# Expert and router biases folded into shifted weights, with the front of the scan reordered

**Trace summary.** One profiled execution on the slowest core, in us unless ns is written; L12 is line 12 of the kernel. 1 busy time (PEld: TensorE's weight loads), 2 busy tenths in 40 slices (PEclk: granted clock), 3 DMA queues, 4 the chain that ended last, 5 costly groups with the idle time before them and its releaser, 6 DMA issues. The chain is left out here.

```text
span 236.1 us, 3614 instructions; the slowest of 8 cores (232.8 to 236.1 us)
## 1 busy us (share of the span) xinstructions
PE 195.4 (83%) x1222; PEld 128.0 (54%) x1222; DVE 178.8 (76%) x413; ACT 115.8 (49%) x217; POOL 90.3 (38%) x134
## 2 busy tenths in 40 slices
PE   7489999875558397799898997879888999998981
PEld 6368776432213153434257654754777998964640
DVE  1249489999999989999889874847999756476442
ACT  8113599996359740762123453439852224424240
POOL 6234007754635443646529451302069400102111
PEclk9759999999965769999999999999999999999998
DMA  4849647302200120200000000000012121000000
GB/s 112 248 123 294 200 188 203 104 10 83 64 25 25 64 92 1 71 17 0 0 3 0 0 1 0 4 0 0 3 14 27 15 23 21 3 0 0 3 22 22
DMA packets 18588, 12.31 MB, mean 52 GB/s; under 512 B 11910, under 2 KB 17034, under 8 KB 18570
## 3 DMA queue, kind: packets, MB, share of 16 engines
q1 hardware_dynamic: 18570, 12.08, 18.2%
HBM read 11.25 MB, written 0.29 MB: 49 GB/s over the span
## 5 line engine op out<-in xcount | busy, mean ns | idle before, releaser
L931 POOL TENSOR_TENSOR shared_region<-shared_region,m_c_sb 128x512 f32<-128x512 f32 x31 | 39.3, 1267 | 17.4 <-DVE shared_region L1378 17.4
L1056 PE MATMUL m_yps<-shared_region,ident 128*128 128x512 f32 x64 | 37.6, 674 | 3.9 <-DVE m_g L1388 3.5
L1227 ACT ACTIVATE shared_region<-m_delta,m_a_neg 128x256 f32<-128x256 f32 x64 | 27.5, 496 | 9.4 <-DVE shared_region L1378 6.9
L1056 PEld LDWEIGHTS m_yps<-shared_region,ident 128*128 128x128 f32 x64 | 13.7, 218 | 8.4 <-issue 5.0
L1046 PE MATMUL m_Bps<-m_bc,m_sel 96*128 96x512 bf16 x22 | 9.3, 428 | 9.5 <-DVE shared_region L1378 9.5
L674 DVE SCALAR_TENSOR_TENSOR f_acc<-f_s,f_gate,f_acc 128x256 f32<-128x256 f32 x30 | 15.0, 500 | 2.5 <-ACT f_s L543 1.5
L543 ACT ACTIVATE f_s<-m_front,scale_back 128x512 f32<-128x512 f32 x12 | 8.2, 687 | 17.0 <-PE m_front L494 17.0
L1378 DVE TENSOR_TENSOR_SCAN shared_region<-shared_region,m_carry,m_Bps 128x256 f32<-128x256 f32 x22 | 15.8, 740 | 0.9
L1367 DVE TENSOR_TENSOR m_Bps<-m_u,m_Bps 128x512 f32<-128x512 f32 x22 | 14.9, 676 | 0.0
L1378 DVE TENSOR_TENSOR_SCAN shared_region<-shared_region,m_Bps 128x256 f32<-128x256 f32 x22 | 14.1, 673 | 0.8
L927 POOL COPY m_carry<-shared_region 128x2 f32<-128x2 f32 x16 | 3.0, 185 | 30.2 <-DVE shared_region L1378 30.2
(11 more groups left out here) (405 smaller groups left out, 506.3 us busy)
## 6 DMA issues: line engine op xcount, KB each, us to landing
m_c_sb<-m_c_rows SPq DMA_DIRECT2D x8, 512.0 KB, 3.8
split_whole<-in_L_ffn_expert_w SPq DMA_DIRECT2D x8, 256.0 KB, 8.0
s_w_in<-in_L_attn_b_W_in SPq DMA_DIRECT2D x2, 656.0 KB, 7.6
m_w_conv<-in_L_attn_a_conv_w SPq DMA_DIRECT2D x1, 1024.0 KB, 9.2
x_res<-in_L_attn_a_x SPq DMA_DIRECT2D x2, 256.0 KB, 7.5
m_w_in<-in_L_attn_a_in_proj_w SPq DMA_DIRECT2D x1, 512.0 KB, 6.6
s_w_out<-in_L_attn_b_W_out SPq DMA_DIRECT2D x1, 512.0 KB, 7.2
shared_region<-s_y SPq DMA_DIRECT2D x32, 16.0 KB, 1.9
```

What stands on the lines that cost most here:

```text
L931: nc.gpsimd.tensor_tensor(hc[:, step % NHC], hs[:, step % NHS], bc_mid(c_sb[:, quad % 2, n % NCQ, :], KD), ALU.mult).then_inc(s_hc, 1)
L1056: nc.tensor.matmul(yps[:].rearrange("p k t -> p (k t)"), ident[:], hc[:, step % NHC].rearrange("p k t -> p (k t)"), start=(n == 0), stop=( ...
L1227: ins = nc.scalar.activation(dA[:, step % NDA, m, :], delta[:, h, m, :], ACT.Exp, scale=a_neg[:, m, n:n + 1])
```

**Timings so far.**

| what | value |
|---|---|
| time, median of 3 runs | 240.09 us (239.27 to 241.12) |
| the profiled execution's own time | 238.19 us |
| span of its slowest core | 236.1 us |
| spans of the 8 cores | 232.8 to 236.1 us |
| mean granted TensorE clock | 0.935 to 0.951 of full speed |
| busy: TensorE, weight loads | 195.4 us (83%), 128.0 us (54%) |
| busy: VectorE, ScalarE, GpSimd | 178.8 us (76%), 115.8 us (49%), 90.3 us (38%) |

**Reference program.**

```python
z = _layernorm(x)                       # no gain, no offset: the features of z sum to zero
logits = z @ router_w + router_b        # (tokens, 8)
full_w = softmax over the top two of logits, zero elsewhere
h = z @ expert_w[e] + expert_b[e]       # (tokens, 256) for each e
combined = sum over e of full_w[:, e] * silu(h[e])
out = combined @ proj_w + proj_b
y = z + out
return norm_w * (y / sqrt(mean(y * y) + EPS))
```

**Modification.** The seventh matmul of each expert pair and the third of the router are gone. For each expert a row c = (W[0] + W[128] - b) / 2 is taken from all rows of W, and z is taken with 1 added in features 0 and 128. As the features of z sum to zero, z @ (W - c) = z @ W, and the two ones add b. The router is treated alike. The row c is made by eight small matmuls, which spread it over the partitions (rows W[0], W[128] and b against a selector); ScalarE takes it to SBUF, and GpSimd subtracts it, with four subtractions of 128 x 1024. The projection's bias is still split and added by a matmul; GpSimd now splits it. Beside that the front is reordered: the z half of in_proj is loaded and computed later, half 1 is turned after the whole convolution of half 0, W_in is squared by VectorE ahead of the scan's inputs, and ScalarE does hT of half 1, the table loads and SiLU of z at other places.

```diff
-class FfnBiases:
+class ProjBias:
...
     def load(self, sp):
-        w, E = self.w, self.E
-        sp.wait_ge(self.cleared, 1)
-        sp.dma_start(self.whole[0:E, 0], w["expert_b"]).then_inc(self.loaded, 16)
-        sp.dma_start(self.whole[E:E + 1, 0], w["proj_b"].unsqueeze(0)).then_inc(self.loaded, 16)
-        sp.dma_start(self.whole[E + 1:E + 2, 0, 0:E], w["router_b"].unsqueeze(0)).then_inc(self.loaded, 16)
-    def take_parts(self, dve):
+        sp.dma_start(self.whole[:, 0], self.w["proj_b"].unsqueeze(0)).then_inc(self.loaded, 16)
...
+class BiasShift:
...
+        self.rows = region[0:3 * E, 0:D]
+        self.selector = region[0:3 * E, first_rows[0]:first_rows[0] + E * P].rearrange("r (e p) -> r e p", p=P)
+        self.shift = region[:, first_rows[1]:first_rows[1] + E * D].rearrange("p (j n) -> p j n", n=EB * D)
+        self.columns = ctx.enter_context(nc.sbuf_tensor("shift_columns", [3 * E, E], F32))
...
+    def load(self, act):
+        w, E = self.weights.w, self.E
+        act.dma_start(self.rows[0:KD * E], w["expert_w"].rearrange("e (k p) n -> p (e k) n", p=P)[0]).then_inc(self.s_rows, 16)
+        act.dma_start(self.rows[KD * E:], w["expert_b"]).then_inc(self.s_rows, 16)
+    def load_router(self, sp):
+        w, router = self.weights.w, self.weights.router
+        for i, row in enumerate((w["router_w"][0], w["router_w"][P], w["router_b"])):
+            sp.dma_start(self.router_rows[:, i], row.partition_broadcast(P)).then_inc(router, 16)
+    def select(self, chain, ident, sem):
+        nc, n = self.nc, 3 * self.E
+        pairs = ident[0:n, 0:KD * self.E].rearrange("r (e k) -> r k e", k=KD)
+        chain.link(nc.gpsimd.tensor_tensor(self.columns[:], pairs[:, 0], pairs[:, 1], ALU.add))
+        nc.gpsimd.tensor_tensor(self.columns[:], self.columns[:], ident[0:n, KD * self.E:n], ALU.subtract).then_inc(sem, 1)
+    def spread_selector(self, act, sem):
+        self.nc.scalar.activation(self.selector, bc_last(self.columns[:], P), ACT.Copy, scale=0.5).then_inc(sem, 1)
+    def spread(self, pe, e, bank):
+        if e == 0:
+            pe.wait_ge(self.s_rows, 32)
+        at = e % self.weights.EB * D
+        return self.nc.tensor.matmul(bank[:, at:at + D], self.selector[:, e, :], self.rows, start=True, stop=True)
+    def take(self, act, j, bank):
+        self.nc.scalar.activation(self.shift[:, j], bank, ACT.Copy).then_inc(self.s_taken, 1)
+    def subtract(self, pool, j, whole):
+        pool.wait_ge(self.s_taken, self.NJ)
+        pool.wait_ge(self.weights.whole[j // 2], 16 * 2 * KD)
+        own = whole[:, j].rearrange("p k e n -> p k (e n)")
+        self.nc.gpsimd.tensor_tensor(own, own, bc_mid(self.shift[:, j], KD), ALU.subtract).then_inc(self.s_shifted, 1)
...
+    def shift_router(self, pool, chain, minus_half):
+        nc, rows, total, w_r = self.nc, self.router_rows, self.router_sum, self.weights.w_r
+        pool.wait_ge(self.weights.router, 64)
+        chain.link(nc.gpsimd.tensor_tensor(total[:], rows[:, 0], rows[:, 1], ALU.add))
+        chain.link(nc.gpsimd.tensor_tensor(total[:], total[:], rows[:, 2], ALU.subtract))
+        chain.link(nc.gpsimd.tensor_tensor(total[:], total[:], minus_half.to_broadcast([P, self.E]), ALU.mult))
+        nc.gpsimd.tensor_tensor(w_r[:], w_r[:], bc_mid(total[:], KD), ALU.add).then_inc(self.weights.router, 1)
...
+    def load_ssd(self, sp):
         for k in range(KD):
...
+    def load_experts(self, sp):
...
+        act.wait_ge(self.shift.s_shifted, j + 1)
         self.nc.scalar.activation(self.weights.parts[:, j, 0].rearrange("p k n -> p (k n)"),
                                   self.whole[:, j].rearrange("p k e n -> p (k e n)"), ACT.Square,
                                   accum_out=self.squares[:, j:j + 1]).then_inc(self.s_sq, 1)
...
-        self.nc.vector.tensor_scalar(self.scale.bias_up[:], self.ones[0:96], self.up_all[0:96, 0:1], None, ALU.mult)
...
         nc.gpsimd.affine_select(out=self.before[:], in_=self.before[:], compare_op=ALU.is_gt, fill=0.0, base=0,
                                 pattern=[[1, E], [-1, E]], channel_multiplier=0).then_inc(self.s_const, 1)
...
-            pe.wait_ge(self.weights.router, 16)
+            pe.wait_ge(self.s_const, 9)
+            pe.wait_ge(self.weights.router, 65)
         for q in range(i % 2, i % 2 + n):
             rps = self.logits[:, q, :]
             for k in range(KD):
-                nc.tensor.matmul(rps, self.zT[:, q, k, :], self.weights.w_r[:, k, :], start=(k == 0), stop=False)
-            mm = nc.tensor.matmul(rps, self.ones[:], self.bias.parts[:, self.bias.RB:], start=False, stop=True)
+                mm = nc.tensor.matmul(rps, self.zT[:, q, k, :], self.weights.w_r[:, k, :], start=(k == 0),
+                                      stop=(k == KD - 1))
...
-                nc.tensor.matmul(hps, z_part[:, q, k, :], self.weights.parts[:, j, w_part, k, :],
-                                 start=(k == 0 and z_part is self.zh and w_part == 0), stop=False)
-        cols = slice(self.EB * D * j, self.EB * D * (j + 1))
-        nc.tensor.matmul(hps, self.scale.bias_up[:], self.bias.parts[:, cols], start=False, stop=True).then_inc(self.s_h, 1)
+                mm = nc.tensor.matmul(hps, z_part[:, q, k, :], self.weights.parts[:, j, w_part, k, :],
+                                      start=(k == 0 and z_part is self.zh and w_part == 0),
+                                      stop=(k == KD - 1 and z_part is self.zl))
+        mm.then_inc(self.s_h, 1)
...
             pe.wait_ge(self.weights.proj, 16)
+            pe.wait_ge(self.bias.placed, 48)
         for k in range(KD):
             nc.tensor.matmul(self.ops, self.cT[:, q, k, :], self.weights.w_p[:, k, :], start=(k == 0), stop=False)
-        nc.tensor.matmul(self.ops, self.ones[:], self.bias.parts[:, self.bias.PB:self.bias.RB], start=False,
+        nc.tensor.matmul(self.ops, self.ones[:], self.bias.parts[:], start=False,
                          stop=True).then_inc(self.s_o, 1)
...
-        nc.scalar.activation(self.zT[:, at], self.turned[:, at], ACT.Copy).then_inc(self.s_zT, n)
+        if i == 0:
+            act.wait_ge(self.s_const, 9)
+        nc.scalar.activation(self.zh[:, at], self.turned[:, at], ACT.Identity, scale=self.scale.Z_UP, bias=self.first_up[:])
+        nc.scalar.activation(self.zT[:, at], self.turned[:, at], ACT.Identity, bias=self.ident[:, 0:1]).then_inc(self.s_zT, n)
...
     HT, XC, CV, Z, DBC, DT = range(6)
...
+        bias.whole = g[0:1]
+        front_banks = ({HT: front[0][:], XC: front[1][:], CV: front[0][:], Z: spare[:],
                         DBC: front[0][:], DT: front[1][:]},
                        {HT: Bps[:, 1].rearrange("p i t -> p (i t)"), XC: mix_bank[:],
                         CV: turn_bank[:], Z: front[1][:], DBC: front[0][:], DT: front[1][:]})
-        order = [(0, HT), (0, XC), (1, HT), (0, CV), (0, DBC), (0, Z), (0, DT), (1, XC), (1, CV), (1, Z), (1, DBC), (1, DT)]
+        order = [(SH, 0), (SH, 1), (0, HT), (SH, 2), (0, XC), (SH, 3), (0, CV), (1, HT), (0, DBC), (0, DT), (1, XC), (0, Z), (1, CV), (1, Z), (1, DBC), (1, DT)]
+        def shift_bank(j):
+            return (Bps[:, 0].rearrange("p i t -> p (i t)"), mix_bank[:], yps[:].rearrange("p k t -> p (k t)"), spare[:])[j]
...
             sp.dma_start(w_conv[:], w["conv_w"].rearrange("j (k p) n -> p j k n", p=P)).then_inc(s_wc, 16)
             sp.dma_start(x_res[:, TB:NT, :], xv[:, TB:NT]).then_inc(s_x[1], 16)
-            column(conv_b, w["conv_b"], s_wc)
+            column(conv_b, w["conv_b"], s_wd)
             rows(w_xp, w["x_proj_w"], s_wd)
             sp.dma_start(w_dt[:], w["dt_proj_w"]).then_inc(s_wd, 16)
             column(dt_b, w["dt_proj_b"], s_wd)
+            sp.dma_start(w_in[:, :, D:], halves[:, :, D:]).then_inc(split.s_ssd, 16)
+            split.load_ssd(sp)
             rows(a_log, w["A_log"], s_wa)
             column(d_skip, w["D"], s_wa)
             sp.dma_start(keep[:], keep_dram.partition_broadcast(P)).then_inc(s_keep, 16)
             bias.load(sp)
...
+            shift.load_router(sp)
             bias.place(sp)
...
             skip_diagonals()
             ffn.constants(pool)
+            bias.take_parts(pool)
+            for j in range(split.NJ):
+                shift.subtract(pool, j, split.whole)
+            pool.wait_ge(shift.s_shifted, split.NJ)
...
                     split.take_root(pool)
+                if n == 12:
...
-                    pe.wait_ge(s_wi, 16)
+                    pe.wait_ge(*(s_wi, 16) if use == XC else (split.s_ssd, 16 * (KD + 1)))
...
-                    pe.wait_ge(*(s_g, 1) if h else (s_sz, 1))
+                    wait_if(pe, s_g, h)
...
                 pe.wait_ge(s_bc3, 1)
                 split.add_up(pe, front[0])
+            def spread_shift(first, last):
+                if first == 0:
+                    pe.wait_ge(s_sel, 1)
+                for e in range(first, last):
+                    mm = shift.spread(pe, e, shift_bank(e // ffn.EB))
```

(115 more changed lines are left out.)

74 lines of the change are left out of this document (25 added, 49 removed).

**Estimate beforehand.** It took TensorE to bound the first FFN's last stretch, VectorE to pace the scan, and chains of waits to bound the last FFN. Savings 1.3 + 0.7 + 0.8 + 0.5 = 3.3 us, from 240.1 to 236.8 us; range 233.2 to 240.0.

**After the run.** Change in run time: +2.2%.

| | before | changed |
|---|---|---|
| median time | 240.24 us (4 runs) | 244.67 us (4 runs, 244.02 to 247.23) |
| ratio | 1 | 1.0218, 95% interval 1.0175 to 1.026 |
| profiled execution's own time | 238.19 us | 244.96 us |
| span of the slowest core | 236.1 us | 243.2 us |
| TensorE, VectorE busy | 195.4, 178.8 us | 201.6, 181.2 us |

The account below looks back on a forecast made before the run.

Parts of the forecast that it names:

- The added GpSimd work was free, as it filled a gap: Ahead of the scan: four GpSimd subtractions of about 2.5 us each fill its gap from 21.5 to 36 us, hardly delaying read-outs.
- The way to the other side: Expert weights: subtractions wait for late weights, ScalarE's squares stand, decays starve VectorE, read-outs begin 5 us late; about 241.5 us.
- the small chance of 0.12: Whole kernel: chance given to slower by over 1%, beside 0.58 for faster by over 1% and 0.30 for within 1%.
- Bias matmuls gone: 2.0 us in both FFNs: Both FFNs: removing bias matmuls saves 1.3 us in the first and 0.7 us in the last; inside the scan, nothing.
- the 1.3 us counted for the first FFN: First FFN's last stretch, TensorE-bound: seven bias matmuls, each holding the pipeline 0.22 us; 1.3 of 1.5 us counted.
- the 0.7 us for the last FFN: Last FFN: the chain of waits passes through three bias matmuls of 0.22 us; with the router's, 0.7 us saved.
- 0.8 us by the new order: Front: the path loses half 1's transposes (0.60 us) and SiLU of z (0.60 us); 0.8 us counted as saved.
- 0.5 us by chance of a better clock: 10 to 20 us: new matmuls fill gaps and could hold the 0.56 clock higher, worth up to 4 us; 0.5 counted.
- the mis-sized term: Front: the eight new matmuls fill waits for hT and xc only in part, allowed for within the 0.8 us.

**Why the prediction was wrong.**

The change was forecast to save 3.3 us of 240.1 and cost 4.4 us: 244.67 us for 236.8, outside the range of 233.2 to 240.0. The main cause is the four subtractions of 128x1024 that the change gave to GpSimd just ahead of the scan. While they run, two kinds of VectorE instructions stand, that is, are shown as busy for longer than their work takes: those with one source and the result in SBUF (a minimum and casts), and those with two inputs in SBUF. Just those compute the scan's inputs, so the scan started at 40.3 us in place of 33.0 (means over the cores). Instructions with a source in PSUM took their usual time. On the slowest core a minimum that takes 0.43 us took 6.49 us and ended 0.29 us after the last subtraction. With the subtractions cut to 2 of 512 columns, and all else of the change kept, the ratio to the kernel before fell from 1.0218 to 0.9983, or 5.6 us. With four subtractions of zeros of the same size put into the kernel before, and no other part of the change, it rose to 1.019 (1.0101 to 1.028).

- **The added GpSimd work was free, as it filled a gap.** This step failed: the sum had no term for it, and it cost 5.6 us. Its sizes were right: 2.5 us each were estimated, 2.33 us measured, and the first read-out (GpSimd's first product of states and C) did not wait for them. But idle time of GpSimd was taken as free without asking what VectorE does meanwhile. The trace before could have warned of it: in GpSimd's gap from 21.5 to 36 us VectorE had the cast, the two-input operations and the minimum. The rows set the minimum and the cast apart from their like out of PSUM: 512 elements in 0.43 us where a copy of 512 from PSUM takes 0.69, and 32x256 in 0.28 us where the cast from PSUM takes 0.42.
- **The way to the other side: late weights hold the squares and starve the decays, late read-outs follow, 241.5 us.** The direction and the culprits were right and the mechanism wrong. On the slowest core the squares of the expert weights began at 45.0 us on ScalarE with no wait, and GpSimd stood idle for 6.75 us before its first read-out. A slowdown of over 1% was given the small chance of 0.12, because only waits between instructions were followed, not what instructions do to each other.
- **Bias matmuls gone: 2.0 us in both FFNs.** Right in kind, too large. Taken out alone, they brought 1.2 us (ratio 0.9948, 0.9907 to 0.9988). From the first scan instruction to the first statistics behind the first FFN the cores took 112.1 us (mean) for 113.1, and from there to the end 88.5 for 88.6. So the 1.3 us counted for the first FFN came largely (1.0), and the 0.7 us for the last FFN did not show (0.1), though single cores scatter by more than that. Why it did not is open.
- **The front: 0.8 us by the new order, 0.5 us by chance of a better clock.** The order may bring the 0.8 us: with short subtractions, and without the small matmuls and copies that make the row c, the scan starts 1.6 us earlier than before and the time is some 1.2 us (0.48%) below that of the kernel before with its bias matmuls out; neither is clear of the spread between runs. The eight small matmuls were the mis-sized term, counted as filling waits in part. On six of the eight cores of the changed kernel TensorE ran most or all of them at its lower level (1.2 GHz for 2.4), where each cost 1.0 us: in_proj, among them, took 3.78 us at 11.24 us on the slowest core where the same count takes 1.99 us later. On two cores some cost 0.5 us. Only four of them lay ahead of the transposes; the convolution began at 16.1 us for 13.5 (means). Leaving out the making of c, with the matmuls ahead of the front back at ten from the six of the change, is worth 0.8%, or 2.0 us (0.9983 to 0.9900). More work in the gaps did not raise the clock: in_proj took 3.6 to 3.8 us on all eight cores of the changed kernel, and 2.0 us on two cores and 3.1 to 3.8 us on six before. With fewer matmuls ahead of it as well, the two causes are not told apart.

That the stall is a lock on shared ports is the reading of the Trainium skill, "SBUF — State Buffer", section "Who interferes with whom", quoted: "The single rule: only the shared port pair causes contention, and it's an exclusive lock." The runs show the stall, its length and which operands suffer; they do not show ports. They also show stalls that outlast the one GpSimd instruction they began in.

What stays open is why VectorE got in between two subtractions in some places and not in others. On one core of the changed kernel a minimum stood over the ends of three back-to-back subtractions (8.81 us), on another it got in after 1.45 us, and with the subtractions of zeros in the kernel before it got in after 1.54 us on all cores. No run here separates the two.

**What to carry to other kernels.**

Do not take an idle stretch of GpSimd as free while VectorE has instructions in it with source and result in SBUF, or with two inputs from SBUF. List VectorE's instructions there with their operands, and price each at up to the rest of the GpSimd work that it may meet (up to 8.9 us here). Whether every one-source instruction within SBUF stands is not shown: those seen were a minimum over 128x512 and casts of 32x256. Here even VectorE doing the subtractions itself, on the path, was 1.5% faster (ratios to the kernel before 1.0065 and 1.0218) than GpSimd doing them beside it. A small extra matmul in a front where TensorE is at its lower level costs double (1.0 us for 0.5): take its price from rows of that stretch, not from a later one.

**What the runs showed of the hardware.**

- A VectorE cast of 32x256 that takes 0.28 us was shown as busy for 8.93 us beside GpSimd's subtractions. The stall is counted in its duration and not as a wait, so the list of waits does not name GpSimd. Here such a stall went across the ends of back-to-back GpSimd instructions:

```profile
26.89 2.34 POOL L180 TENSOR_TENSOR split_whole<-split_whole,shared_region 128x1024 f32<-128x1024 f32 x1
...
33.80 2.33 POOL L180 TENSOR_TENSOR split_whole<-split_whole,shared_region 128x1024 f32<-128x1024 f32 x1
```

These are the first and the last of GpSimd's four on core 2 of the changed kernel, the two between them starting at 29.20 and 31.50; VectorE's minimum there ran from 27.60 to 36.41. Where VectorE did get in, on core 4, the next GpSimd instruction grew from 2.35 to 2.53 us.
- The granted clock in the stage table read 1.00 from 10 to 20 us on a core whose matmuls took twice their later time (3.78 us for 1.99). The time of a known group of matmuls is the surer witness.
- A matmul over 24 partitions and 256 columns in float32 cost as much as one over 128: 1.0 us each, beside 0.94 us for each of in_proj at the same level.
